# A graph layer on one core: the row gathers of the message stage also wait for earlier products of TensorE

### Which function is being tuned?

```python
h = jnp.maximum(_layernorm(x, axis=-1), 0.0)
node_feat = _mlp(x, W_node, b_node, g_node, beta_node)
edge_feat = _mlp(edge_attr, W_edge, b_edge, g_edge, beta_edge)
message = jnp.concatenate([x[row], x[col], edge_feat], axis=1)
message = _mlp(message, W_msg, b_msg, g_msg, beta_msg)   # relu, then normalised over all edges
agg = jax.ops.segment_sum(message, col, num_segments=node_feat.shape[0])
return agg + node_feat
```

### What does the change do?

Ahead of each of the four gathers of block n stands one more wait on TensorE: for the sums of block n-6, the edge product of block n-1, the message product of block n-3, and the folded sums of block n-7. Nothing else differs.

```diff
             g.wait_ge(m_pre.sem, m_pre.at(MT * i + k - 4))
             g.sem_inc(turn, 1)
-            first = (MT * i + k) * SUP
+            n = MT * i + k
+            first = n * SUP
             for t in range(SUP):
+                if t == 0 and n >= 6:
+                    g.wait_ge(s_mm.sem, s_mm.at(n - 6))
+                if t == 1 and n >= 2:
+                    g.wait_ge(r_mm.sem, r_mm.at(n - 1))
+                if t == 2 and n >= 4:
+                    g.wait_ge(m_mm.sem, m_mm.at(n - 3))
+                if t == 3 and n >= 8:
+                    g.wait_ge(f_mm.sem, f_mm.at(n - 7))
                 g.indirect_dma_start(gbuf[:, k % 4, t, :], None, a_tab[:, :],
```

### What did one profiled run look like?

The page is one execution under the profiler, slowest core; times in us unless marked ns, Lnnn a source line. Parts: engine busy times, 40 slices in busy tenths (PEclk is TensorE's granted clock), DMA queues, the critical chain, the costliest instruction groups (busy, mean ns, idle before and its releaser), DMA issues. The chain is left out here.

```text
span 7321.9 us, 118928 instructions
## 1 busy us (share of the span) xinstructions
PE 4880.8 (67%) x30928; PEld 3210.7 (44%) x30928; DVE 3897.1 (53%) x12333; ACT 4078.4 (56%) x8897; POOL 3954.9 (54%) x4115
## 2 busy tenths in 40 slices
PE   5454446666666666666666666666666788888888
PEld 4111113444444434444444444443444556666667
DVE  6666654544444544445544444544454556666665
ACT  4555535555555555555555555555555436666665
POOL 4666645555555555555555555555555535555552
PEclk9555557676666667776777676776676559999998
DMA  5333323333333333333333333333333224444444
GB/s 194 99 104 102 103 60 106 89 99 94 89 104 88 89 104 88 99 94 88 107 89 97 96 87 105 91 95 99 87 108 88 69 64 159 159 167 167 163 156 160
DMA packets 377177, 788.71 MB, mean 108 GB/s; under 512 B 156868, under 2 KB 224468, under 8 KB 360516
## 3 DMA queue, kind: packets, MB, share of 16 engines
q1 hardware_dynamic: 233364, 421.01, 17.7%
q0 software_dynamic: 125872, 170.41, 11.0%
q10 hardware_dynamic: 17280, 189.67, 6.5%
HBM read 533.30 MB, written 247.34 MB: 107 GB/s over the span
## 5 line engine op out<-in xcount | busy, mean ns | idle before, releaser
L978 POOL DMA_INDIRECT gbuf<-a_tab,src_i x2688 | 2605.7, 969 | 2149.0 <-DVE pre L1078 1335.1
L1078 DVE TENSOR_TENSOR pre<-psum,gbuf 128x384 f32<-128x384 f32 x806 | 449.2, 557 | 2298.2 <-remote 1394.4
L1202 ACT ACTIVATE x_all<-psum 128x588 bf16<-128x588 f32 x1260 | 837.5, 665 | 1458.1 <-remote 861.8
L1189 PE MATMUL psum<-x_all 128*128 128x294 bf16 x2520 | 712.4, 377 | 1306.0 <-ACT x_all L1202 595.6
L1065 PE MATMUL psum<-rhs,lhs 128*128 128x96 f32 x6448 | 1230.8, 352 | 0.0
L1065 PEld LDWEIGHTS psum<-rhs,lhs 128*128 128x128 f32 x6448 | 1106.3, 258 | 0.7
L1109 PE MATMUL psum<-msg,oh 128*128 128x388 f32 x1612 | 991.3, 709 | 0.0
L1943 POOL DMA_INDIRECT sq<-t_tab,src_i x704 | 684.1, 972 | 532.0 <-PE psum L1999 380.8
L1189 PEld LDWEIGHTS psum<-x_all 128*128 128x128 bf16 x2520 | 225.4, 118 | 1580.2 <-issue 980.0
L1119 ACT ACTIVATE x_all<-psum 32x97 f32<-32x97 f32 x3224 | 770.1, 239 | 29.6 <-PE psum L1109 1.0
L1039 ACT ACTIVATE lhs<-psum,par 96x512 f32<-96x512 f32 x806 | 543.4, 674 | 305.0 <-remote 151.7
(11 more groups left out here) (234 smaller groups left out, 7427.0 us busy)
## 6 DMA issues: line engine op xcount, KB each, us to landing
adj_tab<-x_all ACTq DMA_DIRECT2D x120, 1543.5 KB
x_all<-adj_tab SPq DMA_DIRECT2D x60, 945.0 KB
nf<-adj_tab SPq DMA_DIRECT2D x60, 882.0 KB
gbuf<-a_tab,src_i POOLq DMA_INDIRECT x3224
x_all<-dst_row SPq DMA_DIRECT2D x806, 64.0 KB
gbuf<-adj_tab SPq DMA_DIRECT2D x60, 756.0 KB
lhs<-adj_tab SPq DMA_DIRECT2D x60, 504.0 KB
x_all<-attr_parts SPq DMA_DIRECT2D x807, 36.0 KB
```

The source lines that it names most:

```text
L978: g.indirect_dma_start(gbuf[:, k % 4, t, :], None, a_tab[:, :], bass.IndirectOffsetOnAxis(ap=src_i[:, first + t:first + t + 1], axis=0)).t ...
L1189: ins = pe.matmul(bank[6 + b][:, 0:HB], low_e[:, n % 2, :], key_e[:, n % 2, b * HB:(b + 1) * HB], start=True, stop=True)
L1202: act.activation(stage[:, :, j * SLOT:(j + 1) * SLOT].rearrange("p (b h) s -> p b h s", b=2), counts.rearrange("p b (h s) -> p b h s", s=S ...
```

### What were the times without the change?

| | before |
|---|---|
| median of 3 runs | 7316.13 us |
| the profiled execution | 7323.68 us |
| its span | 7321.9 us |
| PE busy | 4880.8 us (67%) |
| DVE busy | 3897.1 us (53%) |
| ACT busy | 4078.4 us (56%) |
| POOL busy | 3954.9 us (54%) |
| mean granted TensorE clock | 0.715 |
| first and last gather of the message stage | 1040.6 and 5772.8 us |

### What was predicted before the run?

The prediction took a ring of four buffers, with no engine full, to bound the message stage. Nearly all added GpSimd idleness was off the path; the low end, 18 us passed on, gave 7335 us, range 7245 to 7440.

### What happened to the run time?

The kernel now needs 4.3% less time.

The kernel took 6999.0 us (median of 4 runs, 6996.75 to 7011.38) beside 7314.8 us of the kernel before (median of 4 runs, 7310.54 to 7316.51): a ratio of 0.9573, 95% interval 0.9556 to 0.9589. The profiled execution's span fell from 7321.9 to 6998.4 us, by 323.5 us. From the first addition of gathered rows to the last, the message stage fell from 4729 to 4409 us, so the gain lies there. The mean granted TensorE clock is the same (0.715 and 0.718).

What follows compares the result with a forecast made beforehand.

Steps and rivals of the forecast that it cites:

- the stage is a ring of four buffers: Message stage: addition of block n-4, gathers of n, landing, addition of n, with waits on TensorE between; no engine full.
- VectorE stands 1394.4 us until something remote arrives: Message stage: VectorE idles 1394.4 us at its addition until something remote arrives, one link of the four-buffer ring.
- The waits move gathers later: Gathers starting right after the addition freeing their buffer, 368 times: set ends about 1.5 us later, about 550 us GpSimd idleness.
- is ready: it ends at 3005.08: Second gather's wait: its product, one block back, ends at 3005.08, and the next gather follows 0.30 us later anyway.
- the first and fourth are for products made ahead: First and fourth gathers' waits: TensorE makes their products ahead of those the second and third wait for.
- A delay is off the path: Sets have some 18 us until their addition; one in twenty of 243 remote-last cases passing 1.5 us on costs 18 us.
- The way to the other side: Message stage: pacing by TensorE breaks back-to-back gather runs crowding other transfers; a twentieth of 1394.4 us returns, about 7245 us.

### Why was the prediction wrong?

The main cause of the outcome: while GpSimd issues gathers in a long run, TensorE's completion signals come late (38.1% by over 1 us in the kernel before), and about seven in ten of the late ones pass only after the run has broken, mostly 1.1 to 2.2 us after. In the kernel before, GpSimd often issued two sets of four gathers back to back (189 runs of eight in the stage), and VectorE, ScalarE and TensorE itself then stood for signals of matmuls recorded as long finished: one, recorded as ended at 3010.25 us, rose at 3015.40. The new waits stop GpSimd for just such a signal; that ends the run, and the signal passes sooner (mean delay 1.17 us in place of 1.50). Three kernels show it: breaking the runs by GpSimd's own idle work alone, 1.49 us after each set and with no wait on TensorE, took 6882.84 us (ratio 0.9503); putting the same waits on products so old that they never hold left the time as it was (0.9991); and replacing the gathers by plain loads of fixed rows left 2 signals of 4470 over 1 us late and took 6131.53 us (0.8463). Not shown are how much of the gain each microsecond of delay is worth, and whether GpSimd's issuing or the transfers that it issues hold the signals.

Point by point:

- **No engine is full, and the stage is a ring of four buffers.** That no engine bounds the stage was right. With plain loads in place of the gathers the stage took 3552 us in place of 4729.
- **"VectorE stands 1394.4 us until something remote arrives" was read as transfers landing.** This is the step that failed. It was TensorE's own signals, late: each of the 254 waits ended when the semaphore of the message product rose, and none with a landing. Two things in the profile before could have told it: ScalarE's copies, which need no gathered row, had 861.8 us of such remote waits, and in a stall VectorE and ScalarE restarted within 0.04 us of each other although the matmuls that they needed had ended 4.3 and 3.2 us before. With plain loads in place of the gathers, under more traffic, the additions had no remote waits.
- **The waits move gathers later: about 1.5 us for the third, 550 us of GpSimd's idleness more.** The new waits did bite, the third above all: 114.3 us of GpSimd's idle time stand under the message product's name in 101 waits, and another 432.1 us are remote waits, most of them for late signals of the same product. By the lines that the 1.5 us were read from, the product ends 1.25 us after the gather had been issued (3006.47 to 3007.72), so the term was a little high. What it missed is that the waits give time back: GpSimd's idle time did not grow by 550 us but fell by 377.2 us.
- **The second gather's product "is ready: it ends at 3005.08"; the first and fourth are for products made ahead.** A product is ready when its signal has risen, not when its modelled end stands in the profile; 38.1% of the signals were over 1 us late. The first gather's wait is unneeded: without it the ratio was 0.9551. With the third gather's wait alone it was 0.9601, so one wait is nearly the whole effect.
- **A delay is off the path, because a set has some 18 us until its addition.** No run speaks against it: with four more waits ahead of the gathers the stage still became shorter, by 320 us.
- **The way to the other side: runs of back-to-back gathers crowd other transfers, a twentieth of VectorE's 1394.4 us of remote waits comes back, about 7245 us.** The runs were the right thing to look at, and the victim and the size were wrong. What they held up was TensorE's signals, and 480.1 of the 1394.4 us went, about a third and not a twentieth. The span fell by 323.5 us; I had forecast 7335 us, slower than before, and 6999.0 us lies below my whole range of 7245 to 7440 us.

### What carries over to other kernels?

Where GpSimd issues indirect DMAs beside TensorE, look at how long its runs are, and compare the semaphores' times with the recorded ends of matmuls: several engines starting together on "remote" after TensorE's records have ended are the mark of it. Break the runs by a wait on a recent product of TensorE, which pauses mostly when signals are held (one such wait in each set took the time to 0.9601 of before), or by a fixed break, but only as long as GpSimd's spare time allows (here 1.49 us after each four gathers gained 5%, 2.23 us lost 2.6%). With plain loads in place of all the gathers of the stage the held signals were gone; replacing a part of them was not tried.

### What did the runs show of the hardware?

- TensorE's semaphores rise late inside runs of GpSimd's gathers: in the kernel before, by how long the run had lasted when the matmul ended, 2% were over 1 us late in its first microsecond, 57% in the fourth, 34% in the fifth, 98% in the eighth: the share rises, but not evenly. For runs of eight, which end 9.9 us after their start, 527 of 888 late signals rose between 11.5 and 12 us after it; for runs of six in the kernel after, the peak lies at 8.5 to 9 us. VectorE's and ScalarE's signals are not held (4 in 6215).
- SyncE is slowed as well. The register move ahead of its load of table rows (L1016) took 0.03 us in the median, but over 0.5 us, mostly about 0.7 us, in 168 of 803 cases in the kernel before; with the plain loads in place of the gathers it did in none. What this costs was not measured.
- It is not the same everywhere. In the stage before the messages, with the same kind of gathers, 2.2% of 186 signals of TensorE inside runs were late; in the second layer, some 40% of about 900, with a mean delay of 0.8 to 0.9 us. What makes the difference was not tried.
- A wait that is already met costs GpSimd nothing between gathers: they start 0.30 us after one another with and without one.
- By which path gathers hold TensorE's signals was not found. The Trainium skill, "DMA: Bandwidth & Descriptors", SWDGE vs HWDGE vs iDMA, says that GpSimd writes the descriptors of its DMAs into rings in SBUF, while those of SyncE's are made in hardware and do not touch that path. The kernel with plain loads from SyncE is compatible with a cause on that path, as its held signals vanish (2 of 4470); no run here shows where in the chip they wait.
